# First query and key projected in halves of 256 tokens ahead of the values, identity and mask made on GpSimd

### What does this kernel compute?

```python
xn = layernorm(x)                                      # over channels
q, k, v = (heads(xn @ W.T) for W in (Wq, Wk, Wv))      # 16 heads of 128
q, k = rope(q, cos, sin), rope(k, cos, sin)
a = softmax(where(causal, q @ k.T * 128 ** 0.5 / 128, -inf))
attn = merge(a @ v) / 3.0 @ Wo.T
h = silu((xn @ gate_w.T) * gate_s) * ((xn @ up_w.T) * up_s)
out = x + attn + (h @ down_w.T) * down_s
```

### Which lines change?

The units of the first query and key come first in the weight queue, then the first four value units, two of these ahead of x tiles 2 and 3. TensorE projects query and key in halves of 256 tokens, one pass after the other, interleaved with transposes and with the values, and the warm-up has three parts. The identity is made on GpSimd, and so is the mask, whose place serves first as a sixth staging buffer. GpSimd adds epsilon to the variance ahead of the power. The engines' lists follow the new order. (Blank lines are left out.)

```diff
@@ -45,13 +45,13 @@
 BANK_START = [0, 512, 1024]
 CAUSAL = sum(BANK_WIDTH)
-C_MASK, C_IDENT, C_COS, C_SIN = 0, T, T + P, 2 * T + P
+C_COS, C_SIN = 0, T
 def unit_order():
-    units = [("v", 0, k) for k in range(KD)] + [("q", 0, 0), ("k", 0, 0)]
+    units = [("q", 0, 0), ("k", 0, 0)] + [("v", 0, k) for k in range(KD)]
     for g in range(G):
         units += [("q", HG * g + 1, 0), ("k", HG * g + 1, 0)]
         if g + 1 < G:
@@ -74,12 +74,15 @@
 STAGES = 5
+SPARE_UNIT = STAGES
 J_EARLY, J_FIRST = 1, 6
 FLAGS = 3
 LAST = 4
-WARM_UPS = 19
+WARM_UPS = [24, 6, 3]
 PIECES = [(t, slice(0, D)) for t in range(TT - 1)] + [(TT - 1, slice(0, D // 2)), (TT - 1, slice(D // 2, D))]
@@ -173,6 +176,8 @@
 def lo_engine(u):
     point = POINT[u]
+    if u <= SPARE_UNIT:
+        return "pool" if u < 4 else "dve"
     turn = units_at(point).index(u)
     if point == START or point >= 3 * (H - 1):
         return ("pool", "dve")[turn % 2]
@@ -185,6 +190,17 @@
 EARLY_SIZES, FIRST_SIZES = 3 * J_EARLY, 3 * J_FIRST
 FLAG_SIZES = [EARLY_SIZES, FIRST_SIZES, 3 * J]
 SIZE_ON = ["act" if (i // 3 in (2, J_FIRST - 1) if i < FIRST_SIZES else i % 2 == 0) else "dve" for i in range(3 * J)]
+def stage_turn(u):
+    return u if u < SPARE_UNIT else u - 1
+def staged_before(u):
+    turn = stage_turn(u) - STAGES
+    return turn if turn < SPARE_UNIT else turn + 1
 def share(items, part, parts):
@@ -297,13 +313,13 @@
         p_flag = [p_qk[0], gate_up_banks(0)[0], gate_up_banks(J_FIRST)[0]]
         x_in = [sem(f"x_in{t}") for t in range(TT)]
-        ident_in = sem("ident_in")
         tables_in = sem("tables_in")
         scales_in = sem("scales_in")
-        w_in = [sem(f"w_in{i}") for i in range(STAGES)]
+        w_in = [sem(f"w_in{i}") for i in range(STAGES + 1)]
         w_hi = sem("w_hi")
         w_lo = {e: sem(f"w_lo_{e}") for e in ("pool", "dve")}
         const_set = sem("const_set")
+        mask_set = sem("mask_set")
         warm_set = sem("warm_set")
         st, ag, ve, rs = sem("stats_done"), sem("aggr_done"), sem("veps_done"), sem("rstd_done")
         xn_done, tr_done = sem("xn_done"), sem("tr_done")
@@ -363,6 +379,17 @@
                 return o_done, TT * n + TT
             return {"gate": gate_done, "up": up_done, "down": down_done}[kind], n + 1
+        def staged(u):
+            return mask[:] if u == SPARE_UNIT else stage[:, stage_turn(u) % STAGES]
+        def landed(u):
+            return w_in[STAGES if u == SPARE_UNIT else stage_turn(u) % STAGES]
+        def landings(u):
+            return 16 * (1 if u == SPARE_UNIT else stage_turn(u) // STAGES + 1)
         def score_cols(i):
             bank, at, width = SCORE_AT[i]
             return slice(BANK_START[bank] + at, BANK_START[bank] + at + width)
@@ -377,13 +404,13 @@
                 sp.dma_start(acc[:, t], x_tiles[t]).then_inc(x_in[t], 16)
             def load_unit(u):
-                if u >= STAGES:
-                    sp.wait_ge(w_lo[LO_ON[u - STAGES]], nth(u - STAGES))
-                sp.dma_start(stage[:, u % STAGES], w_dram[u]).then_inc(w_in[u % STAGES], 16)
+                if u > SPARE_UNIT:
+                    before = staged_before(u)
+                    sp.wait_ge(w_lo[LO_ON[before]], nth(before))
+                sp.dma_start(staged(u), w_dram[u]).then_inc(landed(u), 16)
             load_x(0)
-            sp.dma_start(ident[:], const_dram[:, C_IDENT:C_IDENT + P]).then_inc(ident_in, 16)
             load_x(1)
             load_unit(0)
             load_unit(1)
@@ -393,9 +420,8 @@
             load_x(3)
             load_unit(4)
             load_unit(5)
-            for dst, at in ((cos, C_COS), (sin, C_SIN), (mask, C_MASK)):
-                rows, width = dst.shape
-                sp.dma_start(dst[:], const_dram[0:rows, at:at + width]).then_inc(tables_in, 16)
+            for dst, at in ((cos, C_COS), (sin, C_SIN)):
+                sp.dma_start(dst[:], const_dram[:, at:at + T]).then_inc(tables_in, 16)
             for u in range(6, len(UNITS)):
                 load_unit(u)
                 if u == FFN0:
@@ -414,9 +440,9 @@
                 u = INDEX[unit]
                 pe.wait_ge(w_lo[LO_ON[u]], nth(u))
-            def warm_up():
+            def warm_up(part):
                 pe.wait_ge(warm_set, 1)
-                for _ in range(WARM_UPS):
+                for _ in range(WARM_UPS[part]):
                     pe.matmul(p_o[:, 0:2 * P], y[:, 0, HI, 0, 0:P], y[:, 0, HI, 0, 0:2 * P], start=True, stop=True)
             def transpose_x(t):
@@ -425,6 +451,31 @@
                     mm = pe.transpose(p_x[t][:, k * P:(k + 1) * P], xn[t % 2][:, k * P:(k + 1) * P], ident[:])
                 mm.then_inc(tr_done, 1)
+            def first_part(c, k, cols, x_part, w_part, start, stop):
+                return pe.matmul(p_qk[c][:, cols], w_of(w_part, "qk"[c], 0, 0)[:, k * DH:(k + 1) * DH],
+                                 xt[:, x_part, k, cols], start=start, stop=stop)
+            def first_high(part):
+                pe.wait_ge(tr_hi, 2 * part + 2)
+                for c in range(2):
+                    pe.wait_ge(w_hi, INDEX["qk"[c], 0, 0] + 1)
+                    for k in range(KD):
+                        first_part(c, k, slice(2 * part * P, 2 * (part + 1) * P), HI, HI, k == 0, False)
+            def first_low_inputs(part):
+                pe.wait_ge(tr_lo, 2 * part + 2)
+                for c in range(2):
+                    for k in range(KD):
+                        first_part(c, k, slice(2 * part * P, 2 * (part + 1) * P), LO, HI, False, False)
+            def first_low_weights(part):
+                for c in range(2):
+                    wait_unit("qk"[c], 0, 0)
+                    for k in range(KD):
+                        mm = first_part(c, k, slice(2 * part * P, 2 * (part + 1) * P), HI, LO, False, k == KD - 1)
+                    if part:
+                        mm.then_inc(qk_done[c], 1)
             def project(h, c):
                 wait_unit("qk"[c], h, 0)
                 pe.wait_ge(tr_lo, TT)
@@ -441,16 +492,14 @@
                 return pe.matmul(v_bank(0, t)[:], xt[:, x_part, k, t * P:(t + 1) * P], w_of(w_part, "v", 0, k),
                                  start=(k, x_part, w_part) == (0, HI, HI), stop=(k, w_part) == (KD - 1, LO))
-            def high_values(t):
-                pe.wait_ge(tr_hi, t + 1)
-                for k in range(KD):
+            def high_values(t, ks):
+                for k in ks:
                     pe.wait_ge(w_hi, INDEX["v", 0, k] + 1)
                     values_part(t, k, HI, HI)
+                for k in ks:
+                    values_part(t, k, LO, HI)
             def low_values(t):
-                pe.wait_ge(tr_lo, t + 1)
-                for k in range(KD):
-                    values_part(t, k, LO, HI)
                 for k in range(KD):
                     wait_unit("v", 0, k)
                     mm = values_part(t, k, HI, LO)
@@ -586,18 +635,25 @@
                     for t in tiles:
                         down_tile(J - 1, t, full).then_inc(tile_done, 1)
-            warm_up()
-            pe.wait_ge(ident_in, 16)
+            warm_up(0)
+            pe.wait_ge(const_set, 4)
             transpose_x(0)
+            warm_up(1)
             transpose_x(1)
-            high_values(0)
-            low_values(0)
-            high_values(1)
+            warm_up(2)
+            first_high(0)
+            first_low_inputs(0)
             transpose_x(2)
+            first_low_weights(0)
+            high_values(0, range(2))
             transpose_x(3)
-            low_values(1)
-            project(0, 0)
-            project(0, 1)
+            high_values(1, range(2))
+            first_high(1)
+            first_low_inputs(1)
+            first_low_weights(1)
+            for t in range(2):
+                high_values(t, range(2, KD))
+                low_values(t)
             values(0, 2)
             values(0, 3)
             for s in range(H):
...
@@ -731,22 +787,22 @@
                                      accum_out=lo_size[:, i:i + 1]).then_inc(lo_size_act, 1)
             first = units_at(START)
-            split_units(first[0:2])
+            split_units(first[0:1])
             split_x(0)
+            split_units(first[1:2])
+            split_x(1)
+            split_x(2)
             split_units(first[2:4])
-            split_x(1)
-            split_units(first[4:5])
-            split_x(2)
             split_x(3)
-            split_units(first[5:7])
-            split_v(0, 0)
-            split_v(0, 1)
-            split_units(first[7:8])
+            split_units(first[4:6])
             swap_halves(0, 0)
             swap_halves(1, 0)
+            split_v(0, 0)
             split_qk(0, 0)
+            split_v(0, 1)
+            split_qk(1, 0)
+            split_units(first[6:8])
             split_v(0, 2)
-            split_qk(1, 0)
             split_units(first[8:])
             split_v(0, 3)
             sizes = [i for i in range(3 * J) if SIZE_ON[i] == "act"]
```

(57 more changed lines are left out.)

### Where does the old version spend its time?

How to read it: one execution, slowest core, us unless ns; L and a number is a source line. 1 busy time by engine, 2 the same in 40 slices (tenths; PEclk the granted TensorE clock), 3 DMA queues, 4 the chain that set the end, 5 groups by cost and what they waited for, 6 DMA issues and landing times.

```text
span 335.7 us, 4824 instructions; the slowest of 8 cores (333.6 to 335.7 us)
## 1 busy us (share of the span) xinstructions
PE 324.5 (97%) x1617; PEld 275.2 (82%) x1617; DVE 217.0 (65%) x459; ACT 210.6 (63%) x457; POOL 171.6 (51%) x177
## 2 busy tenths in 40 slices
PE   6899999999999999999999999999999997999994
PEld 5688888888888888888888888888888876878883
DVE  3956767578666665758474646779899963651334
ACT  2358677779857565778474648698888765742220
POOL 1634655556975353586644545788977543110003
PEclk9599999999999999999999999999999999999998
DMA  7951320112741202036402020438647367000003
GB/s 183 284 134 34 96 64 0 63 64 62 158 103 54 64 2 62 31 96 131 121 0 62 4 62 19 138 112 173 136 126 191 108 165 189 0 0 0 2 0 129
DMA packets 15881, 28.72 MB, mean 86 GB/s; under 512 B 1904, under 2 KB 2032, under 8 KB 15856
## 3 DMA queue, kind: packets, MB, share of 16 engines
q1 hardware_dynamic: 15856, 28.40, 31.9%
HBM read 27.34 MB, written 1.05 MB: 85 GB/s over the span
## 4 chain that ended last, share of the span: by engine, by line
PE 79%; issue 11%; DMA 4%; DVE 2%; POOL 2%; ACT 1%; POOLq 0%; SPq 0%; DVEq 0%; ACTq 0%
PE p_q L216 14%; PE p_k L216 14%; PE p_v L216 13%; PE p_o L216 11%; PE p_sc L481 9%; PE p_y L511 9%; PE p_sc L493 5%; DMA w_stage<-in_w 2%; PE p_y L441 2%; DMA acc<-in_x 1%; PE p_y L216 1%; PE p_v L441 1%; POOL w_ring L798 1%; POOL acc L846 1%; DVE probs L901 1%
## 5 line engine op out<-in xcount | busy, mean ns | idle before, releaser
L798 POOL TENSOR_TENSOR w_ring<-w_stage,w_ring 128x512 fp32r<-128x512 f32 x60 | 77.0, 1303 | 56.9 <-ACT w_ring L662 56.9
L816 POOL TENSOR_TENSOR swap<-swap,sin 64x512 f32<-64x512 f32 x32 | 41.6, 1300 | 30.2 <-ACT swap L672 30.0
L662 ACT ACTIVATE w_ring<-w_stage 128x512 fp32r<-128x512 f32 x85 | 49.1, 629 | 11.7 <-DMA w_stage<-in_w 11.5
L216 PE MATMUL p_q<-xt,w_ring 128*128 128x512 f32 x216 | 52.5, 391 | 0.0
L216 PE MATMUL p_k<-xt,w_ring 128*128 128x512 f32 x216 | 52.1, 389 | 0.0
L682 ACT ACTIVATE probs<-probs,neg_max 128x512 f32<-128x512 f32 (+1 forms) x64 | 35.2, 553 | 26.1 <-DVE neg_max L917 26.1
L811 POOL TENSOR_SCALAR probs<-probs,inv_sum 128x512 f32<-128x512 f32 (+1 forms) x64 | 36.8, 593 | 28.2 <-DVE inv_sum L924 28.2
L917 DVE CUSTOM_DVE_ANT_0 probs<-p_sc,mask 128x512 f32<-128x512 f32 (+1 forms) x64 | 28.9, 489 | 30.3 <-PE p_sc L481 28.6
L216 PEld LDWEIGHTS p_k<-xt,w_ring 128*128 128x128 f32 x216 | 40.5, 188 | 8.4
L216 PEld LDWEIGHTS p_q<-xt,w_ring 128*128 128x128 f32 x216 | 39.5, 188 | 7.8 <-issue 0.2
L216 PE MATMUL p_v<-w_ring,xt 128*128 128x512 f32 x156 | 38.8, 397 | 0.0
(11 more groups left out here) (127 smaller groups left out, 472.8 us busy)
## 6 DMA issues: line engine op xcount, KB each, us to landing
w_stage<-in_w SPq DMA_DIRECT2D x97, 256.0 KB, 3.1
acc<-in_x SPq DMA_DIRECT2D x4, 256.0 KB, 5.5
out<-acc SPq DMA_DIRECT2D x4, 256.0 KB, 2.7
mask<-in_const SPq DMA_DIRECT2D x1, 256.0 KB, 4.4
down_s<-in_down_s SPq DMA_DIRECT2D x1, 256.0 KB, 4.3
cos<-in_const SPq DMA_DIRECT2D x1, 128.0 KB, 3.7
sin<-in_const SPq DMA_DIRECT2D x1, 128.0 KB, 4.2
ident<-in_const SPq DMA_DIRECT2D x1, 64.0 KB, 2.3
```

The source lines that it names most:

```text
L216: mm = pe.matmul(out, w(a), x(b), start=start and i == 0, stop=stop and i == len(passes) - 1)
L662: nc.scalar.activation(w_part(u, HI), stage[:, u % STAGES], ACT.Copy).then_inc(w_hi, 1)
L798: nc.gpsimd.tensor_tensor(w_part(u, LO), stage[:, u % STAGES], w_part(u, HI).bitcast(F32), ALU.subtract).then_inc(w_lo["pool"], 1)
L816: nc.gpsimd.tensor_tensor(swap[0:2 * ROT, c], swap[0:2 * ROT, c], sin[:], ALU.mult).then_inc(qk_sin[c], 1)
```

### How fast was the old version?

| | us |
| --- | --- |
| time, median of 3 runs | 339.68 (338.73 to 383.57) |
| time of the profiled execution | 337.89 |
| its span on the slowest core (333.6 to 335.7 on the eight) | 335.7 |
| busy in it: PE, PEld | 324.5 (97%), 275.2 |
| busy in it: DVE, ACT, POOL | 217.0, 210.6, 171.6 |

### What was predicted before the run?

TensorE, busy for 97% of the span, was taken to bound the kernel. The terms summed to +0.5 us, within their own error of 1.5 us, so no change was forecast: 339.2 us, range 337.0 to 341.3.

### Faster or slower?

The kernel now needs 0.81% more time.

The changed kernel takes 342.25 us (median of 5 runs, 341.71 to 343.04), the kernel before 339.71 us beside it: a ratio of 1.0081, 95% interval 1.0057 to 1.0105. It is slower by 2.5 us, under 2% but well outside the noise. (The ratios here leave out disturbed runs, such as the highest of before, 383.57 us.)

The account below looks back on a forecast made before the run.

Parts of the forecast that it names:

- only the start of head 0's scores matters: TensorE's work from head 0's first scores on stays the same, so only their start, 29.40 us before, counts.
- TensorE waiting "some 1 us" for tiles 2 and 3: Amid query and key, tiles 2 and 3 come behind a GpSimd root and a normalisation meeting a split: +1.0 us.
- the strongest way to a slower end: Tiles 2 and 3 come so late through GpSimd's longer chain that both halves wait, some 3 us: about 342.5 us.
- The sum: All terms ahead of head 0's scores added: -2.0 - 0.4 + 1.3 + 0.6 + 1.0 = +0.5 us, error 1.5 us.
- A clock gain of 2.0 us: First value products and second x transpose lose about 2.0 us at the lower clock; warm-ups should win most back.
- x tile 1 sooner by 0.4 us: Without the identity's DMA in front, x tile 1 lands perhaps 0.4 us sooner at the start.
- Its transpose, said hardly to move: Tile 1's transpose hardly moves, as the normalisation before it still collides with GpSimd's first weight split (1.48 us).
- the first useful product 0.4 us sooner instead of later: Query and key need two x tiles before the first product, a copy of 0.6 us later: +0.6 us.
- 48 narrow products at +1.3 us: Query and key as 48 products of 256 columns instead of 24 of 512 cost 7.1 us against 5.8.

### Why was the prediction wrong?

The prediction was no change, 339.2 us within 337.0 to 341.3. The kernel took 342.25 us. The main cause is the new order: it put the chain that makes x tiles 2 and 3 (the last two of four tiles of 128 tokens: landing, statistics, power, normalisation, transpose) onto TensorE's path. With the order undone, and with it the halves, the warm-ups and the lists, and everything else of the change kept, the kernel took 337.35 us, 0.9966 of before (0.9938 to 0.9994), while the whole change took 1.0081 of before. With halves and warm-ups kept, and only tiles 2 and 3 moved ahead of two weights in the queue and tile 3 normalised right behind tile 2, it took 338.06 us, as before the change (0.9956 to 1.0005 of it). In the changed kernel the scores of head 0 start 22.06 us behind VectorE's statistics of tile 2 on each of the three cores whose clock stayed up, and 22.5 to 22.7 us behind them on the other five.

- **That only the start of head 0's scores matters: right.** It moved from 30.0 to 33.7 us; what follows took 304.9 and 304.7 us.
- **The step that failed: TensorE waiting "some 1 us" for tiles 2 and 3.** Between its first useful product and the scores it waited 3.75 us on core 2, where it had waited for nothing before, and 3.2 us on the mean of the eight cores, against 0.3 us before. (On each core 0.56 us of it is a wait for a bank of values, not for a tile.) The mechanism had been named: tiles behind GpSimd's power, and a normalisation that meets a weight split. Tile 2's and tile 3's normalisations now took 1.49 to 1.52 us on every core; before, tile 2's took 0.55 us. A wait of 3 us was even given as the strongest way to a slower end, at 342.5 us; it was the size that went into the sum that was wrong. Two links were left out of it. VectorE starts on tile 2 when it did before (statistics at 11.3 us on the mean in both), but before, 16 value products stood ahead of that tile's transpose (5.1 us on core 2), and now 16 narrow ones of half a query and a key (2.4 us there). And VectorE's new list puts tile 1's low part behind tile 2's statistics, and tile 3 wholly behind tile 2's low part, so that the fourth transpose comes 3.8 us after the third, against 0.8 us before. With tiles 2 and 3 ahead of two weights in the queue the kernel took 338.81 us, and with tile 3 normalised right behind tile 2 it took 339.42 us.
- **The sum: gains and waits were added as if they were independent.** What TensorE saves ahead of a wait for tile 2 only makes that wait longer, as the fixed 22.06 us from tile 2 to the scores shows. The terms came to +0.5 us, and even that is not in the forecast, which lies 0.5 us below the median of before (339.68 us).
- **A clock gain of 2.0 us: there, but lost in the waits.** Before, all eight cores took 4.33 to 5.45 us for their first 12 value products, and 2.88 us for 12 later. The granted clock there is 0.50 (1.2 GHz) on six cores; on cores 2 and 3 the record says 1.00, and only the pace shows the lower level. The 2.0 us were read on core 2. After, the warm-ups did hold 1.00 (2.4 GHz) up to the first query products, four in 0.74 us on every core, and the scores still came later, on the three cores that kept it as well (32.8 against 30.0 us on the mean). On the other five the clock fell to 0.50 in or right behind the wait for tile 1's low part, which cost them some 0.55 us (the distance from tile 2 to the scores, 22.6 against 22.06 us on the mean). With tiles 2 and 3 first in the queue all eight cores showed 1.00.
- **x tile 1 sooner by 0.4 us: too small.** Its statistics start at 4.6 instead of 5.9 us on the mean, 1.3 us, as it now follows tile 0 directly. Its transpose, said hardly to move, came 1.0 us sooner (8.2 instead of 9.2 us), and the first useful product 0.4 us sooner instead of later. The sooner tile 1 is the likeliest reason why the change without its order is faster than before; it was not run apart from the other constants.
- **48 narrow products at +1.3 us: near in size, for another reason.** In a row, four start every 0.48 us, 0.12 us each, which makes 5.8 us for 48 against 5.5 us for the 24 wide ones. But eight of the twelve groups of four stand next to a wait, a transpose or wide products and take 0.56 to 0.64 us there, so that core 2 spent 6.8 us on the 48. The scores were a poor measure of a 256-column product, since their nine narrow ones are of mixed widths.

The Trainium skill, page "TensorE: Matmul & The Clock Gate", section "Architectural detail: the array is 16× 32×32, not 1× 128×128", says that VectorE works through its instructions strictly first in, first out. The trace agrees: on core 0 VectorE stood idle for 1.57 us, until 11.95 us, for tile 2's DMA, while the input of tile 1's low part had been ready since 10.66 us.

The same notes, the Trainium skill, page "SBUF — State Buffer", section "SBUF: two separate sides", say that VectorE in some of its modes and GpSimd lock a port pair for a whole instruction. The trace agrees roughly in size: a normalisation that began 0.07 us after GpSimd's 1.28 us split ended 0.29 us after it and took 1.50 us, one with GpSimd idle 0.55 us.

### What carries over to other kernels?

When work is reordered at a start, ask of each piece not only how long it is but which arrivals it needs, and how many microseconds of work that needs none of the next arrivals stand in front: on core 2, 5.1 us of values covered the wait for a tile, and 2.4 us of query and key did not. Then look, core by core, at the distance from an arrival to the end of the stage: where it is the same on every core (22.06 us here), that arrival is on the path, and work saved elsewhere in front of it is not time saved. Read the in-order lists of all engines for an instruction whose input is ready but which stands behind one that waits for a DMA. And a change of several parts is worth taking apart even if it loses as a whole: here one part gained 0.3% and the other lost more than 1% (1.0081 over 0.9966 is 1.0115).

### What was not expected of the hardware?

Two transfers of 256 KB ahead in one queue delayed the next by some 2 us, with eight cores loading at once: VectorE waited for tile 2 until 11.3 us on the mean in the changed kernel and had it by 10.7 us in another execution with the same queue, but by 8.9 us with the tile ahead of the two. That is an estimate of some 1 us each.

The granted clock fell in a wait of 1.6 us: core 0 of the changed kernel was idle from 8.7 to 10.7 us, busy for 1.2 us, idle again from 11.9 to 13.5 us, and fell to 0.50 within the second gap; core 2, with a gap of 1.5 us in place of it (10.6 to 12.1 us) and 0.7 us in place of the first, stayed at 1.00.
